# Seven half products in place of eight for Q in eleven of 32 steps

### Which function is being tuned?

```python
def _L0_xattn_ref(q, k, v, Wq, Wk, Wv, Wd):
    Q = (q @ Wq.T).reshape(b, s, HKV, exp, DK)
    K = (k @ Wk.T).reshape(b, s, HKV, DK)
    V = (v @ Wv.T).reshape(b, s, HKV, DV)
    scores = jnp.einsum('bqhed,bkhd->bheqk', Q, K) * scale
    scores = jnp.where(causal, scores, jnp.finfo(scores.dtype).min)
    attn = jnp.einsum('bheqk,bkhd->bqhed', jax.nn.softmax(scores, axis=-1), V)
    return attn.reshape(b, s, H * DV) @ Wd.T
...
x = x + jnp.tanh(g_xattn[0]) * _L0_xattn_ref(_layernorm(x, axis=-1), ctx_4096, ctx_4096, L0_xattn_Wq, L0_xattn_Wk, L0_xattn_Wv, L0_xattn_Wd)
x = x + jnp.tanh(g_ffn[0]) * _L0_ffn_ref(_layernorm(x, axis=-1), L0_ffn_qweight, L0_ffn_weight_scale, L0_ffn_weight_zero_point, L0_ffn_bias)
```

### What was edited?

For the last three groups of the third block and all eight of the last, each pair of heads is a 2 by 2 product: two heads by two halves of the input channels, with two halves of the channels by two halves of the tokens (256 each). It is formed by seven half products instead of eight, in Winograd's form: products 1 and 2 take weights and tokens as they are, 3 takes sums of the weights, 4 sums of the tokens, and 5, 6 and 7 both. `run(m, r, i)` is product i of pair r: two chunks in three passes, 6 matmuls of 256 columns, 84 for both pairs. Sums of the weights (`mix_weights`, on GpSimd, with high and low parts made on ScalarE and VectorE) are made once per group in steps 7 to 18 and kept in DRAM; sums of the normed tokens are made once for each of the two blocks, split and transposed by DMA. Some products accumulate in one PSUM bank, between which ScalarE copies the bank to SBUF, and VectorE adds bank and copy to form each quadrant of Q. The third and fourth tile of Y of a step before a fast one move into the next step, between the half products. The norm of the next block moves from the fifth to the fourth group of the block, buffers are shared in other ways, and the scale of Q is doubled.

```diff
-Q_SCALE = 2.0 ** -12
+Q_SCALE = 2.0 ** -11
...
+        FIRST_FAST = 2 * GROUPS + 5
+        FIRST_BLOCK = FIRST_FAST // GROUPS
+        RUN = ((0, 1), (0, 5), (0, 2), (0, 6), (0, 7), (0, 3), (1, 1), (1, 5), (1, 2), (1, 6), (1, 7), (1, 3))
+        def fast(m):
+            return FIRST_FAST <= m < STEPS
...
+        BANK_X, BANK_Y, BANK_Z = (pa[0], av[1]), (pa[1], pa[1]), (av[0], av[0])
+        def quadrant(c, r, head, tokens):
+            return q[:, c, tokens * BPB // 2:(tokens + 1) * BPB // 2, :, 2 * r + head, :]
...
+        MIX_STEPS = (7, 9, 10, 13, 14, 15, 17, 18)
+        MIX_ORDER = tuple((FIRST_FAST + i) % GROUPS for i in range(GROUPS))
...
+            def transpose_mixed(tb, some):
+                if tb == 2:
+                    sp.wait_ge(wq_lo, HPG * GROUPS)
+                else:
+                    sp.wait_ge(s_lo, HPG * GROUPS)
+                for t, c, i in some:
+                    sp.wait_ge(t_hi, TILES * (tb - FIRST_BLOCK) + t + 1)
+                    sp.wait_ge(t_lo, TILES * (tb - FIRST_BLOCK) + t + 1)
+                    sp.dma_start(tT[tb % 2][:, c, i, t * P:(t + 1) * P], th[:, t, c, i * P:(i + 1) * P],
+                                 transpose=True).then_inc(t12_ld if t >= 2 else t3_ld if i < 2 else t4_ld, 16)
...
+            def mix_weights(g):
+                pool.wait_ge(s_ld, 16 * (g + 1))
+                two = raw_s.rearrange("p (r e) n -> p r e n", e=2)
+                a11, a12 = two[:, :, 0, 0:HK], two[:, :, 0, HK:D]
+                a21, a22 = two[:, :, 1, 0:HK], two[:, :, 1, HK:D]
+                pool.tensor_tensor(a22, a22, a21, ALU.add).then_inc(s_mix, 1)
+                pool.tensor_tensor(a21, a11, a21, ALU.subtract).then_inc(s_mix, 1)
+                pool.wait_ge(s_mix, 4 * g + 2)
+                pool.tensor_tensor(a11, a22, a11, ALU.subtract).then_inc(s_mix, 1)
+                pool.wait_ge(s_mix, 4 * g + 3)
+                pool.tensor_tensor(a12, a12, a11, ALU.subtract).then_inc(s_mix, 1)
+            def mix_norm(tb):
+                call, done = NORMS.index((1, tb)), 4 * (tb - FIRST_BLOCK)
+                pool.wait_ge(k_lo, GROUPS * (tb - 1) + 6)
+                pool.wait_ge(x_hi, TILES * (call + 1))
+                wait_x_lo(pool, TILES * (call + 1) - 1)
+                b11, b21 = xn[:, 0:2, 0:HK], xn[:, 0:2, HK:D]
+                b12, b22 = xn[:, 2:4, 0:HK], xn[:, 2:4, HK:D]
+                pool.tensor_tensor(b12, b12, b11, ALU.subtract).then_inc(t_mix, 1)
+                pool.wait_ge(t_mix, done + 1)
+                pool.tensor_tensor(b22, b22, b12, ALU.subtract).then_inc(t_mix, 1)
+                pool.wait_ge(t_mix, done + 2)
+                pool.tensor_tensor(b21, b21, b22, ALU.subtract).then_inc(t_mix, 1)
+                pool.tensor_tensor(b11, b22, b11, ALU.subtract).then_inc(t_mix, 1)
...
+            def copy_p1(m, r):
+                act.wait_ge(r_mm, run_count(m, r, 1))
+                wait(act, quad_lo, 3 * (pair_count(m, r) - 3) + 1)
+                act.copy(p1[:, r, :], half(BANK_X[r])).then_inc(p1_ok, 1)
+            def copy_p5(m, r):
+                act.wait_ge(r_mm, run_count(m, r, 5))
+                wait(act, quad_lo, 3 * (pair_count(m, r) - 2) + 2)
+                act.copy(p5, half(BANK_Y[r])).then_inc(p5_ok, 1)
+            def copy_u2(m, r):
+                act.wait_ge(r_mm, run_count(m, r, 6))
+                wait(act, quad_lo, 3 * (pair_count(m, r) - 1))
+                act.copy(u2, half(BANK_X[r])).then_inc(u2_ok, 1)
+            def quad_hi(ready, count, r, head, tokens, part):
+                act.wait_ge(ready, count)
+                return act.activation(quadrant(HI, r, head, tokens), by_batch(part), ACT.Copy, scale=Q_SCALE)
+            def hi_11(m, r):
+                quad_hi(c11_ok, pair_count(m, r), r, 0, 0, p1[:, r, :]).then_inc(quad_hi_ok, 1)
+            def hi_22(m, r):
+                quad_hi(c22_ok, pair_count(m, r), r, 1, 1, p5).then_inc(quad_hi_ok, 1)
+            def hi_12(m, r):
+                quad_hi(c12_ok, pair_count(m, r), r, 0, 1, u2).then_inc(quad_hi_ok, 1)
+            def hi_21(m, r):
+                quad_hi(q_mm, 4 * m + 2 * r + 2, r, 1, 0, half(BANK_X[r])).then_inc(q_hi, 2)
...
+                if fast(m):
+                    copy_p1(m, 0)
+                    exp(n, 0)
+                    copy_p5(m, 0)
+                    copy_u2(m, 0)
+                    exp(n, 1)
+                    hi_11(m, 0)
+                    p_part(n, 0)
+                    hi_22(m, 0)
+                    hi_12(m, 0)
+                    copy_p1(m, 1)
+                    hi_21(m, 0)
+                    p_part(n, 1)
+                    copy_p5(m, 1)
+                    copy_u2(m, 1)
+                    hi_11(m, 1)
+                    hi_22(m, 1)
+                    hi_12(m, 1)
+                    p_transposed(n, 0)
+                    hi_21(m, 1)
+                    k_part(m)
+                    p_transposed(n, 1)
+                    av_part(n, 0)
+                    av_part(n, 1)
+                    v_part(m)
...
+            def add_11(m, r):
+                dve.wait_ge(r_mm, run_count(m, r, 2))
+                dve.wait_ge(p1_ok, pair_count(m, r))
+                dve.tensor_tensor(p1[:, r, :], half(BANK_Z[r]), p1[:, r, :], ALU.add).then_inc(c11_ok, 1)
+            def add_22(m, r):
+                dve.wait_ge(r_mm, run_count(m, r, 7))
+                dve.wait_ge(p5_ok, pair_count(m, r))
+                dve.tensor_tensor(p5, half(BANK_X[r]), p5, ALU.add).then_inc(c22_ok, 1)
+            def add_12(m, r):
+                dve.wait_ge(r_mm, run_count(m, r, 3))
+                dve.wait_ge(u2_ok, pair_count(m, r))
+                dve.tensor_tensor(u2, half(BANK_Y[r]), u2, ALU.add).then_inc(c12_ok, 1)
+            def quad_low(m, r, at, head, tokens, part):
+                dve.wait_ge(quad_hi_ok, 3 * pair_count(m, r) - 3 + at)
+                lo_part(quadrant(LO, r, head, tokens), by_batch(part), Q_SCALE, quadrant(HI, r, head, tokens), quad_lo)
+            def lo_11(m, r):
+                dve.wait_ge(c11_ok, pair_count(m, r))
+                quad_low(m, r, 1, 0, 0, p1[:, r, :])
+            def lo_22(m, r):
+                dve.wait_ge(c22_ok, pair_count(m, r))
+                quad_low(m, r, 2, 1, 1, p5)
+            def lo_12(m, r):
+                dve.wait_ge(c12_ok, pair_count(m, r))
+                quad_low(m, r, 3, 0, 1, u2)
+            def lo_21(m, r):
+                dve.wait_ge(q_hi, 4 * m + 2 * r + 2)
+                dve.scalar_tensor_tensor(out=quadrant(LO, r, 1, 0), in0=by_batch(half(BANK_X[r])), scalar=Q_SCALE,
+                                         in1=quadrant(HI, r, 1, 0), op0=ALU.mult, op1=ALU.subtract).then_inc(q_lo, 2)
...
+                def y_late(j):
+                    y_part(n - 1, j)
+                    if g == 0:
+                        ln_bn(call, j)
+                if fast(m):
+                    scores(n, 0)
+                    scores(n, 1)
+                    add_11(m, 0)
+                    normalise(n, 0)
+                    add_22(m, 0)
+                    add_12(m, 0)
+                    lo_11(m, 0)
+                    lo_22(m, 0)
+                    lo_12(m, 0)
+                    normalise(n, 1)
+                    lo_21(m, 0)
+                    p_part(n, 0)
+                    y_late(2)
+                    p_part(n, 1)
+                    add_11(m, 1)
+                    y_late(3)
+                    add_22(m, 1)
+                    add_12(m, 1)
+                    lo_11(m, 1)
+                    lo_22(m, 1)
+                    lo_12(m, 1)
+                    lo_21(m, 1)
+                    if ffn is not None:
+                        ffn_scaled(t0)
+                    k_part(m)
+                    if g == 2 and tb == BLOCKS - 1:
+                        for t in LATE:
+                            ffn_zero(t)
+                    if ffn is not None:
+                        ffn_scaled(t0 + 1)
+                        ffn_scaled(t0 + 2)
+                    if call is not None and g == 0:
+                        ln_stats(call)
+                    av_part(n, 0)
+                    av_part(n, 1)
+                    if ffn is not None:
+                        ffn_scaled(t0 + 3)
+                    v_part(m)
...
+            def run(m, r, i):
+                tb = m // GROUPS
+                par = tb % 2
+                if (r, i) == (0, 1):
+                    pe.wait_ge(q_back[m % 2], backs(m))
+                    pe.wait_ge(s_back[m % 2], 16 * ((m - FIRST_FAST) // 2 + 1))
+                    if m % GROUPS == 0:
+                        transposed(pe, NORMS.index((1, tb)))
+                    pe.wait_ge(k_hi, m)
+                    pe.wait_ge(k_lo, m)
+                elif (r, i) == (0, 5):
+                    pe.wait_ge(v_hi, m)
+                    pe.wait_ge(v_lo, m)
+                elif (r, i) == (0, 2):
+                    pe.wait_ge(av_hi, 4 * (m - 1) - 1)
```

(139 more changed lines are left out.)

324 lines of the change are left out of this document (230 added, 94 removed).

### What does the profiler show before the change?

How to read it: one execution, slowest core, us unless ns; L and a number is a source line. 1 busy time by engine, 2 the same in 40 slices (tenths; PEclk the granted TensorE clock), 3 DMA queues, 4 the chain that set the end, 5 groups by cost and what they waited for, 6 DMA issues and landing times.

```text
span 1054.9 us, 19976 instructions
## 1 busy us (share of the span) xinstructions
PE 1017.7 (96%) x7842; PEld 569.2 (54%) x7842; DVE 682.1 (65%) x1374; ACT 456.6 (43%) x917; POOL 233.9 (22%) x245
## 2 busy tenths in 40 slices
PE   5889999999999999999999999999999999999995
PEld 3455555555555555555555554555555555555542
DVE  6856677777577666765466556755556664555678
ACT  5767676676533243333334333244433322333322
POOL 1355565465604000210002100210000300000013
PEclk9999999999999999999999999999999999999998
DMA  7757645445355632345422743333432443224111
GB/s 278 235 153 272 216 163 182 161 135 157 102 178 196 149 90 66 141 133 137 132 71 70 206 134 121 109 119 93 131 122 108 133 137 126 62 86 143 64 36 60
DMA packets 90219, 142.61 MB, mean 135 GB/s; under 512 B 31248, under 2 KB 64016, under 8 KB 79504
## 3 DMA queue, kind: packets, MB, share of 16 engines
q1 hardware_dynamic: 90128, 141.34, 42.0%
HBM read 94.11 MB, written 25.17 MB: 113 GB/s over the span
## 4 chain that ended last, share of the span: by engine, by line
PE 87%; DVE 7%; ACT 3%; issue 2%; DMA 1%; SPq 0%; DVEq 0%; ACTq 0%
PE pa L1295 42%; PE py L1295 30%; PE av L1408 5%; PE pp L1391 3%; PE ps L1375 2%; PE py L1466 2%; PE pp L1375 2%; DVE q L897 1%; DVE sc L943 1%; DMA raw_q<-in_wqT 1%; DVE sc L954 1%; DVE row_max L941 1%; DVE sc L937 1%; ACT q L677 1%; PE av L1442 0%
## 5 line engine op out<-in xcount | busy, mean ns | idle before, releaser
L1295 PE MATMUL pa<-xT,wq 128*128 128x512 f16 x1536 | 342.7, 379 | 9.5 <-DVE q L897 6.7
L1295 PE MATMUL py<-wd,att 128*128 128x512 f16 x1488 | 336.2, 379 | 0.8 <-issue 0.8
L1295 PEld LDWEIGHTS pa<-xT,wq 128*128 128x128 f16 x1536 | 145.8, 98 | 189.9 <-issue 22.5
L1295 PEld LDWEIGHTS py<-wd,att 128*128 128x128 f16 x1488 | 143.3, 98 | 159.1 <-issue 1.1
L677 ACT ACTIVATE q<-pa 128x512 f16<-128x512 f32 x128 | 75.7, 591 | 264.3 <-PE pa L1295 264.3
L976 DVE SCALAR_TENSOR_TENSOR xacc<-py,f_y,xacc 128x512 f32<-128x512 f32 x128 | 95.7, 747 | 125.0 <-PE py L1295 124.9
L728 ACT ACTIVATE att<-av 128x256 f16<-128x256 f32 x256 | 80.8, 384 | 145.7 <-PE av L1408 145.2
L967 DVE SCALAR_TENSOR_TENSOR att<-av,att 128x256 f16<-128x256 f32 x256 | 93.3, 416 | 67.1 <-ACT att L728 66.9
L897 DVE SCALAR_TENSOR_TENSOR q<-pa,q 128x512 f16<-128x512 f32 x128 | 87.7, 685 | 57.0 <-ACT q L677 54.2
L1295 PE MATMUL pa<-wv,cT 128*128 128x128 f16 x1536 | 96.2, 219 | 0.0
L1295 PEld LDWEIGHTS pa<-wv,cT 128*128 128x128 f16 x1536 | 89.9, 98 | 0.9
(11 more groups left out here) (131 smaller groups left out, 1060.1 us busy)
## 6 DMA issues: line engine op xcount, KB each, us to landing
wq<-kept_q SPq DMA_DIRECT2D x24, 1024.0 KB, 7.1
wd<-kept_d SPq DMA_DIRECT2D x23, 1024.0 KB, 4.8
v_dup<-v_nat SPq DMA_DIRECT2D x128, 128.0 KB, 2.4
raw_d<-in_wdT SPq DMA_DIRECT2D x8, 1024.0 KB, 10.1
kept_q<-wq SPq DMA_DIRECT2D x8, 1024.0 KB, 8.8
kept_d<-wd SPq DMA_DIRECT2D x8, 1024.0 KB, 5.4
raw_q<-in_wqT SPq DMA_DIRECT2D x7, 1024.0 KB, 5.6
wk<-kept_k SPq DMA_DIRECT2D x24, 256.0 KB, 7.3
```

The source lines that it names most:

```text
L1295: last = pe.matmul(out, stationary(a, i), moving(b, i), start=(i == 0 and (a, b) == PASSES[0]), stop=(i == count - 1 and (a, b) == PASSES[ ...
```

### How fast was the old version?

| | before |
|---|---|
| median of three runs | 1058.12 us |
| the profiled execution | 1056.85 us, span 1054.9 us |
| TensorE busy | 1017.7 us, 96% |
| VectorE busy | 682.1 us, 65% |
| ScalarE busy | 456.6 us, 43% |
| GpSimd busy | 233.9 us, 22% |
| chain that ended last | 87% on TensorE, 7% on VectorE |

### What was expected?

TensorE's work per step was taken to bound the last two blocks; Q's saving of 12.3 us in eleven steps, less 1 us allowed for stalls, gave 1046 us, 8 times in 10 between 1043 and 1051.

### What happened to the run time?

About level: a run takes 0.24% less time than it did.

The changed kernel takes 1055.01 us (median of 20 runs, 1053.02 to 1059.29), the kernel before 1057.38 us (20 runs, 1055.80 to 1060.26). The ratio is 0.9976, 95% interval 0.9967 to 0.9985. The forecast of 1046 us (1043 to 1051) was missed; the outcome lies within 0.3% of the kernel before, which the forecast gave a chance of 0.04. The profiled execution of the changed kernel took 1054.98 us.

What follows compares the result with a forecast made beforehand.

Steps and rivals of the forecast that it cites:

- TensorE's work sets the time of an undisturbed step: Last two blocks: TensorE, busy 31.88 to 31.95 us of every 32, sets the pace as long as nothing new makes it wait.
- its own terms for VectorE: Per fast step, six sums and eight low parts instead of four: some 3.1 us more, giving VectorE 20 to 21 us in 32.
- copies and sums, placed behind two tiles of Y: Fast steps: copies and sums come ahead of the half product waiting for them; the tightest has 0.6 us to spare.
- strongest rival: Every fast step waits over 1.2 us, softmax coupled to copies on ScalarE, plus late transposes: 1062 us; chance of slower 0.04.
- The gain of a step: Q in each of eleven steps falls from 10.4 to 9.2 us, by 1.1 us a step, 12.3 us in all.
- The price of a 256-column matmul: TensorE's Q work: 0.110 us per 256-column matmul, from runs of different length, against 0.216 us for 512 columns.
- I allow 1 us for stalls: Allowance of 1 us for stalls, named after transposes for the mixed block that may end late at steps 21 and 24.
- the weights' sums against GpSimd's idle time: Steps 7 to 18: the weights' sums were called small beside GpSimd's idle time.
- late transposes at steps 21 and 24: Transposes for the mixed block may end late at these steps; 1 us allowed for stalls.

### Why was the prediction wrong?

The main cause: the half products saved 15.5 us, and 12.5 us of that were lost again in steps at the border of the change, where the forecast had allowed 1 us. Below, the 32 steps are counted from 0, a step lasts from its first score matmul to that of the next, and a fast step is one of the eleven (20 to 30) that form Q by seven half products.

- **That TensorE's work sets the time of an undisturbed step was right.** In seven of the eleven fast steps the seven half products cost nothing but their own time: 28.86 us against 30.27, no wait, although ScalarE and VectorE do more (13.5 and 21.4 us of 32; the forecast said 14 and 20 to 21, where its own terms for VectorE, 18.35 and 3.1, make 21.5). The forecast that copies and sums, placed behind two tiles of Y, would be in time held there. So its strongest rival, a wait of over 1.2 us in every fast step, did not come about.
- **The gain of a step was undersized.** It was priced at 1.12 us (10.36 to 9.24 us), 12.3 us in all; the traces have Q at 10.58 us before and 9.17 us after, 1.41 us a step and 15.5 us in eleven. The price of a 256-column matmul was right (0.655 us / 6 = 0.109 us, forecast 0.110). What was missed is a wait inside the old Q: the fourth head's first matmul started 0.43 us after the one before it instead of 0.22 us, since it waits for VectorE's low part of the second head, which leaves the same PSUM bank. In the trace of the kernel before that low part ended at 958.51 us and the fourth head began at 958.66. The matmul price was taken from rows of 12 and 24 matmuls, which have no such start, and the new order does away with it. The Trainium skill, TensorE: Matmul & The Clock Gate, Back-to-back issue gap, gives N / 2.4 + 2.5 ns as the isolated gap of a warm matmul of N columns, by estimate 109 ns at 256 columns and 216 ns at 512, but a measured 131 ns at 512 columns for a stream of weight loads and matmuls. Here every matmul has its own weight load and streams ran at 109 and 216 ns: the trace agrees with the formula and not with the figure for streams, and the measurement holds.
- **The step that failed is "I allow 1 us for stalls".** In its place came 12.5 us in seven steps, before and among the fast steps, four fifths of the 15.5 us: 10.5 us of new waits of TensorE, 1.4 us of a lower clock behind one of them, and small change. Two places make 11.0 of the 12.5. That the kernel came out faster at all is the larger gain outweighing stalls that were not foreseen. (The forecast's own sum, 1058.12 - 12.3 + 1, is 1046.8 us.)
- **First place, steps 10 to 12, 4.7 us: the preparation.** The forecast weighed the weights' sums against GpSimd's idle time and did not look at VectorE, which makes four low parts of 0.70 us for each group's sums and in step 10 has three unpacked weight chunks of the linear layer, 2.3 us each, besides. TensorE waited 2.14 us for the last chunk, and the clock fell to 0.50 after it. With the preparation alone and no step with seven half products, the kernel took 1062.29 us, ratio 1.0032 to the kernel before, and the steps 10 to 12 lost the same 4.7 us. With VectorE's low parts in steps 9 and 10 cut to eight columns they lost 0.8 us. With only the weight chunks put back in their old places they lost 3.2 us, which is also what they lost, chunks unmoved, in two kernels where the clock did not fall. So the low parts are the cause, and not the chunks' place.
- **Second place, step 20, the first fast one, 6.35 us: the border.** In an undivided step two tiles of Y (5.2 us) at its end cover what VectorE has left over. Step 19 hands them on to step 20, which brings step 20's scores 5.2 us closer while VectorE has the norm (now a step earlier) and the linear layer's updates to finish. VectorE came to the scores at 683.93 us, 6.3 us after the step's start (1.7 us after it once the linear layer's updates were moved away), and TensorE waited 3.55 us, through exp on ScalarE, for copies and sums. Some 1.8 us of the lateness, an estimate, is that the last three updates took 4.00 us beside GpSimd's work, where three at 0.74 us each take 2.2. With the preparation alone, the norm as early but Y undivided and Q by the old order, step 20 lost only 0.3 us. The forecast followed a fast step in the middle of the run and never the first one, whose neighbour is of the other kind.
- **The same step waits 2.40 us for the output weight**, since it can be asked for only after Y's last tile, which has moved into the step, and five transposes of 1.2 to 1.3 us stand ahead of it in SyncE's queue. With the 18 transposes of step 20 left out (and VectorE's low parts in steps 9 and 10 cut as above), steps 20 and 21 fell from 35.21 and 29.10 us to 32.76 and 28.87, and the kernel took 1048.54 us, ratio 0.9907. The forecast named late transposes at steps 21 and 24, but as data that comes late; TensorE waited for none of them. What they did was hold up another load in the queue.
- **The stalls of step 20 did not clear one by one.** With the output weight asked for first, step 20 gained 2.4 us and step 21 lost 4.4: 1056.05 us. With VectorE's updates moved away as well, the wait for VectorE fell from 3.55 to 1.3 us and that for the weight grew to 4.0: 1055.94 us. With the transposes out of the way too, five runs took 1047.05 to 1047.54 us three times and 1052.42 and 1052.75 us; in the profiled one, 1052.42 us, the weight still came 12.5 us after its issue, in a burst that kept the DMA engines full for 10 us. The fast step reads one more megabyte than the old one, and SyncE begins the burst only after the stores of the linear layer. Why the weight lands late in some runs stays open, and so does what the three short ones did in step 20.
- **The range was too narrow for this.** The gain of an undisturbed step was good to 0.3 us; the ends of the run of fast steps and the steps that prepare it were priced at 1 us without a look at one of them. What VectorE's wait alone costs stays open: each profile without it has a longer wait for the weight.

### What carries over to other kernels?

Where a change saves a fixed amount per step, read the undisturbed step for the gain, and then walk the first changed step and each step that prepares for it, engine by engine, with what the step before leaves over; here those gave back 11 of 15.5 us. Work handed from one step to the next (two tiles of Y) takes the cover from everything that ran behind it, so the step behind the handing one is to be checked. And an engine that only issues DMAs is an engine with a busy time: 18 transposes, 1.2 to 1.3 us from one issue to the next, fill most of a 29 us step, and whatever is issued behind them is late by that much.

### What did the runs show of the hardware that was not expected?

- After a wait of 2.14 us in step 11 TensorE's granted clock went to 0.50 in one profile and not in another: where the output weight was asked for first, TensorE had the same wait of 2.14 us there, the clock stayed at 1.00 from 398 to 406 us, and step 11 took 39.9 us instead of 41.32. Of the four kernels that left this part as the change has it, two had the step at 41.32 us and two at 39.9. The fall is worth 1.4 us and comes or not from one execution to another. After the wait of 2.40 us in step 20 the clock stayed at 1.00; after waits of 3.00, 3.48 and 4.03 us in three of the other kernels it was at 0.50 to 0.53.
- VectorE's operations with two inputs in SBUF are slower while GpSimd works: of the zero-row updates (128x512, fp32) the two that ran wholly beside GpSimd's low parts took 1.64 us each and one by itself 0.74, and the subtraction of the row maximum (128x512) took 1.49 us instead of 0.69, while the scores' masking, with one input in PSUM, kept its 0.74 us. GpSimd's own operation went from 1.16 us to 1.60. The Trainium skill, GPSIMD Engine Reference, Specifications, says that GpSimd shares its SBUF interfaces with VectorE, with contention for VectorE's instructions with two SBUF inputs; the trace agrees (1.64 us against 0.74). It bears on the result: by the estimate above it made VectorE some 1.8 us later at the first fast step.
